# One GpSimd power for two layer norms, with all engines' step orders rewritten, in the last stage of a two-layer kernel

## The chip, the cores and the metric

The kernel runs on one core of a Trainium2 chip. The metric is the device time of one execution in microseconds (us); the time before is the median of 3 runs. A profiled execution gives a trace of the engines: TensorE (PE, with its weight loads apart as PEld), VectorE (DVE), ScalarE (ACT), GpSimd (POOL) and the DMA queues, which SyncE (SP) and GpSimd feed. Each engine executes its own list of instructions in order, and instructions of different engines are tied by semaphores alone.

## The reference

An input of 16 sequences of 256 tokens with 128 channels goes through four residual parts, each behind a layer norm:

```python
x = L0_attn_x
x = x + _L0_attn_ref(_layernorm(x, axis=-1), L0_attn_w_qkv, L0_attn_w_out)
x = x + _L0_ffn_ref(_layernorm(x, axis=-1), L0_ffn_Wr, L0_ffn_W1, L0_ffn_W2)
x = x + _L1_attn_ref(_layernorm(x, axis=-1), L1_attn_W_Q, L1_attn_W_K, L1_attn_W_V)
x = x + _L1_ffn_ref(_layernorm(x, axis=-1), L1_ffn_W_r, L1_ffn_W_k, L1_ffn_W_v, L1_ffn_mu_r, L1_ffn_mu_k)
```

The first part is linear attention within each sequence, the second a top-2 mixture of 8 experts. The last stage of the kernel, which this document is about, computes the end of the second part and the third and fourth part. The third part works within a token:

```python
Q = (input_seq_embs @ W_Q.T).reshape(B, L, H, hd)      # 16 heads of 8; K and V alike
sK = jax.nn.softmax(jnp.swapaxes(K, -1, -2), axis=-1)  # over the heads
tran_V = jnp.einsum('bldh,blhe->blde', sK, V)
out = jnp.einsum('blhd,blde->blhe', jax.nn.softmax(Q, axis=-1), tran_V)
```

The fourth is a gated layer that mixes each token with the one before it:

```python
r = jax.nn.sigmoid(jnp.einsum('btc,dc->btd', xr, W_r))
k_act = jnp.square(jax.nn.relu(jnp.einsum('btc,dc->btd', xk, W_k)))
out = r * jnp.einsum('btc,dc->btd', k_act, W_v)
```

`_layernorm` subtracts the mean and divides by the root of the variance plus 1e-5. The kernel gets that reciprocal root as a power: (variance + eps) to the exponent -0.5.

## The kernel before

All of the token matrix lies in SBUF as X, 128 partitions by 32 tiles of 128 channels. Three stages follow each other: attention and routing, the experts, and the last stage. In the last stage the work is cut into B = 16 steps t of one sequence (two tiles, 256 tokens). The helper `run_steps(count, stages)` writes each engine's list: a stage function with its lag is called once per outer step, in the order in which the pairs stand, with t = outer step minus lag. So the order of the pairs sets the order of an engine within a step, and the lag sets how many steps a stage comes behind; nothing else decides the order.

What one t goes through in the last stage, with the engine and the names used later:

- GpSimd gathers four expert rows for each token (`gather_experts0`, `gather_experts1`, two indirect DMAs each, into one of four buffers e), ScalarE weighs them (`weigh_experts0`, `weigh_experts1`, L593), GpSimd adds them to X (`add_experts`, L423 and L425).
- TensorE transposes X (`turn_x2`, L1006), ScalarE moves the result out of PSUM (`evac_x2`), TensorE projects (`project_v`, L1175, with a column for the mean, and `project_qk`, L1164).
- ScalarE takes the third norm's mean (`center3`, L611), its sums of squares (`squares3`, L577) and the variance (`variance3`, L586). GpSimd makes the power (`rsqrt3`, L433, 128x2). VectorE takes maxima and differences of Q and K (`maxima`, L918 to L928). ScalarE takes the exponentials with the power as their scale (`exps_qk0`, `exps_qk1`, L627).
- VectorE multiplies K and V (`products_kv`, L940, two of 128x1024) and takes the sums and their reciprocals (`sums`, L947 to L963). TensorE adds up over the heads by transposes into PSUM (`sum_heads0`, `sum_heads1`, L1182, 8 each), ScalarE evacuates (`evac_p`), TensorE folds (`fold_heads`, L1201). VectorE multiplies with Q (`products_q0`, `products_q1`, L974), TensorE adds up with X (`sum_channels0`, `sum_channels1`, L1182, 9 each), ScalarE evacuates (`evac_x3`), TensorE transposes back and takes the mean (`turn_x3`, L1227 and L1228).
- ScalarE writes X (`keep_x3`), takes the fourth norm's mean, squares and variance (`center4`, `squares4`, `variance4`, again L577 and L586). GpSimd makes its power (`rsqrt4`, L441, 128x2) and the product of mean and power (nmr, L444). ScalarE applies the norm (`apply4`, L469), TensorE transposes (`turn_y4`), ScalarE evacuates (`evac_y4`).
- TensorE mixes (`mix_rk`, L1241 to L1247), ScalarE does `gate_mix`, TensorE `mix_values` (L1256), VectorE `gate_values` (L992), GpSimd `finish` (L452), and SyncE stores.

Most intermediate tiles have two buffers, used by t modulo 2.

Of the kernel before, what the change touches and what calls it, by code (L numbers as in the profile page):

```python
# [40 lines left out]
def build(nc, x, wa, w1, w2, mu, out):  # L41
# [29 lines left out]
    with ExitStack() as ctx:  # L71
# [126 lines left out]
        spare_c = sb("spare_c", [P, 1])  # L198
        square_sum4 = two("square_sum4", [P, TPB])
# [19 lines left out]
        norm_names = "squares0 squares veps nmean rstd nmr"  # L219
        N3 = {n: sem("c1_" + n) for n in norm_names.split()}  # L220
        N4 = {n: sem("c2_" + n) for n in norm_names.split()}
        xn_stored = [sem(f"xn_stored{i}") for i in range(2)]
# [26 lines left out]
        consts = 17  # L249

# [63 lines left out]
        def _(pool):  # L314
# [105 lines left out]
            def add_experts(t):  # L420
                rows = X[:, bass.ts(t, TPB), :]
                pool.wait_ge(C["weighed"], TPB * K * (t + 1))
                pool.tensor_tensor(rows, rows, e[t % 4][:, :, 0, :], ALU.add).then_inc(C["x2_0"], 1)  # L423
                pool.wait_ge(C["x2_0"], t + 1)
                pool.tensor_tensor(rows, rows, e[t % 4][:, :, 1, :], ALU.add).then_inc(C["x2"], 1)  # L425

            def rsqrt3(t):
                i = t % 2
                pool.wait_ge(N3["veps"], t + 1)
                if t >= 2:  # L430
                    pool.wait_ge(C["qke"], t - 1)
                    pool.wait_ge(C["rks_std"], t - 1)
                pool.tensor_tensor(norm1["rstd"][i][:], norm1["veps"][i][:], neg_half[:], ALU.pow)\  # L433
                    .then_inc(N3["rstd"], 1)
# [12 lines left out]
            def finish(t):  # L447
# [7 lines left out]
                (rsqrt4, 5), (finish, 9), (gather_experts1, 1), (gather_experts0, 0), (rsqrt3, 2), (add_experts, 1)])  # L455
# [3 lines left out]
        def _(act):  # L459
# [121 lines left out]
            def variance(t, nb, norm, square_sums):  # L581
                i = t % 2
                act.wait_ge(norm["squares"], t + 1)
                if t >= 2:
                    act.wait_ge(norm["rstd"], t - 1)
                act.activation(nb["veps"][i][:], square_sums[i][:], ACT.Copy, bias=EPS, scale=1.0 / D)\  # L586
# [29 lines left out]
            def variance3(t):  # L616
                variance(t, norm1, N3, square_sum3)

            def exps_qk(t, n):
# [6 lines left out]
                act.wait_ge(N3["rstd"], t + 1)  # L626
                act.activation(qke[i][:, n, :], qk[i][:, n, :], ACT.Exp, scale=norm1["rstd"][i][:, n:n + 1])\  # L627
# [32 lines left out]
            def variance4(t):  # L660
                variance(t, norm2, N4, square_sum4)

            def apply4(t):
# [4 lines left out]
                normalize(t, N4, norm2, C, "y4", y4, lambda n: X[:, t * TPB + n, :])  # L668
# [4 lines left out]
            def gate_mix(t):  # L673
# [12 lines left out]
                (weigh_experts0, 0), (evac_y4, 4), (center3, 1), (squares3, 1), (variance3, 1), (evac_p, 2),  # L686
                (weigh_experts1, 0), (keep_x3, 3), (center4, 3), (exps_qk0, 1), (squares4, 3), (variance4, 3),
                (gate_mix, 4), (exps_qk1, 1), (evac_x2, 0), (apply4, 3), (evac_x3, 2)])


        @block.vector
        def _(dve):
# [239 lines left out]
            def products_kv(t):  # L932
# [5 lines left out]
                for n in range(TPB):  # L938
                    dve.wait_ge(C["qke" if n else "qke0"], t + 1)
                    dve.tensor_tensor(*outer_kv(i, n), ALU.mult).then_inc(C["p1" if n else "p1_0"], 1)  # L940

            def sums(t):
                i = t % 2
                dve.wait_ge(C["qke"], t + 1)
                eq_ = qke[i][:, :, 0:D].rearrange("p n (h d) -> p n h d", d=HD)
                ek_ = qke[i][:, :, D:].rearrange("p n (h d) -> p n d h", d=HD)
# [5 lines left out]
                dve.reciprocal(rks[i][:], ksum[i][:]).then_inc(C["rks"], 1)  # L952
                dve.wait_ge(C["rqs"], t + 1)
                dve.tensor_tensor(qn0[i][:].rearrange("p n (h d) -> p n h d", d=HD), eq_,
                                  rqs[i][:].unsqueeze(3).to_broadcast([P, TPB, HEADS, HD]), ALU.mult)\
                    .then_inc(C["qn0"], 1)
                dve.wait_ge(C["rks"], t + 1)
                dve.tensor_tensor(rks_std[i][:], rks[i][:],
                                  norm1["rstd"][i][:].unsqueeze(2).to_broadcast([P, TPB, HD]), ALU.mult)\
                    .then_inc(C["rks_std"], 1)  # L960
                dve.wait_ge(C["qn0"], t + 1)
# [25 lines left out]
            def gate_values(t):  # L987
# [9 lines left out]
                (products_q0, 2), (products_q1, 2), (products_kv, 1), (sums, 1), (maxima, 0), (gate_values, 5)])  # L997
# [3 lines left out]
        def _(pe):  # L1001
# [248 lines left out]
            def mix_values(t):  # L1250
# [10 lines left out]
                (mix_rk, 4), (sum_channels0, 2), (turn_x2, 0), (sum_channels1, 2), (sum_heads0, 1), (turn_y4, 3),  # L1261
                (project_v, 0), (project_qk, 0), (sum_heads1, 1), (mix_values, 5), (turn_x3, 2), (fold_heads, 1)])
# [29 lines left out]
```

## Time and profile before

| what | value |
|---|---|
| median of 3 runs | 401.36 us (401.13 to 401.87) |
| profiled execution, its time | 401.8 us |
| profiled execution, its span (first to last instruction) | 399.9 us |
| mean granted TensorE clock | 0.920 of full speed |
| busy shares of the span: PE, DVE, ACT, POOL | 84%, 77%, 67%, 59% |
| first gather of the last stage | 223.59 us from the start of the span |

The table's busy shares are averages over three stages with different limits. The page's chain of waits follows the work back from the last instruction, the timeline prints instructions in order of time, and the view of stretches gives each engine's busy time between two points. Times in the trace are from the start of the span. A record's duration is not its pitch: instructions of one engine overlap at their ends by some tens of nanoseconds, on TensorE by more, so differences of starts are used where a group's cost is wanted. TensorE writes two records for each of these fp32 matrix products.

### The profile page before, as it was taken

The page shows a single profiled execution, that of the slowest core. Times are in us where ns is not written, and L with a number is a line of the kernel's source. Part 1 is how long each engine was busy: PE and PEld are TensorE (multiplying, and loading weights), DVE is VectorE, ACT ScalarE, POOL GpSimd, SP SyncE. Part 2 cuts the span into 40 slices and gives each one's busy share as a digit, 9 for nine tenths or more (in the row PEclk, how much of TensorE's full clock was granted, in tenths as well). Part 3 has the DMA queues.
Part 4 walks back from the last instruction along what each step waited for, and adds up shares of the span by engine and source line. Part 5 has one row for each costly group of instructions (what it writes and reads, how often), then busy time and mean ns, then how long its engine had stood idle before and what let it go on. Part 6 is the DMA issues. An engine that isn't in the chain of part 4 may idle for free.

```text
span 399.9 us, 7353 instructions
## 1 busy us (share of the span) xinstructions
PE 334.9 (84%) x2180; PEld 295.3 (74%) x2180; DVE 306.0 (77%) x722; ACT 268.9 (67%) x781; POOL 235.3 (59%) x379
## 2 busy tenths in 40 slices
PE   2799999636469999999998038899999999999971
PEld 1589999515248888888886027799999989999961
DVE  2699998789338988889875028999999999999900
ACT  3579898540058787877875044788888888877750
POOL 7356663530577666666500487688888888883331
PEclk9999999955569999999999668999999999999986
DMA  4012211130211335442411111111111111110010
GB/s 157 27 30 80 64 45 41 40 118 2 79 52 54 99 114 151 125 143 90 125 54 52 52 39 35 26 35 37 32 40 41 39 49 49 45 49 15 15 46 33
DMA packets 15942, 24.20 MB, mean 61 GB/s; under 512 B 3488, under 2 KB 9632, under 8 KB 15904
## 3 DMA queue, kind: packets, MB, share of 16 engines
q1 hardware_dynamic: 11808, 15.35, 11.7%
q0 software_dynamic: 4096, 8.40, 8.2%
q8 instruction: 18, 0.29, 0.3%
q14 instruction: 20, 0.16, 0.1%
HBM read 15.34 MB, written 8.39 MB: 59 GB/s over the span
## 4 chain that ended last, share of the span: by engine, by line
PE 69%; POOL 9%; DVE 8%; issue 7%; ACT 3%; DMA 2%; POOLq 0%; DVEq 0%; ACTq 0%; SPq 0%
PE psum L1182 15%; PE psum L1116 4%; PE psum L1118 4%; PE psum L1117 4%; PE psum L1131 3%; PE psum L1129 3%; PE psum L1130 3%; PE psum L1164 3%; PE psum L1006 3%; POOL e L409 2%; PE psum L1175 2%; PE psum L1039 2%; PE psum L1241 2%; POOL rstd L357 2%; PE psum L1201 2%
## 5 line engine op out<-in xcount | busy, mean ns | idle before, releaser
L395 POOL DMA_INDIRECT xg<-xn_dram,SIDX x64 | 64.0, 999 | 50.5 <-DVE SIDX L843 19.6
L409 POOL DMA_INDIRECT e<-eo_dram,EIDX x64 | 62.5, 977 | 42.4 <-DMA eo_dram<-eo 25.4
L1182 PE MATMUL psum<-ident,p 128*128 128x128 f32 x512 | 64.9, 275 | 0.0
L1182 PEld LDWEIGHTS psum<-ident,p 128*128 128x128 f32 x512 | 58.4, 142 | 2.0 <-DVE p L940 0.2
L883 DVE TENSOR_TENSOR hlo<-h,hhi 128x512 fp32r<-128x512 f32 x64 | 43.5, 688 | 20.3 <-ACT hhi L559 19.9
L557 ACT ACTIVATE h<-psum 128x512 f32<-128x512 f32 x64 | 37.7, 589 | 18.8 <-PE psum L1118 18.0
L559 ACT ACTIVATE hhi<-h 128x512 fp32r<-128x512 f32 x64 | 40.5, 633 | 2.0
L974 DVE TENSOR_TENSOR p<-qn,psum 128x1024 f32<-128x1024 f32 x32 | 37.6, 1218 | 4.9 <-PE psum L1201 4.9
L940 DVE TENSOR_TENSOR p<-qke,psum 128x1024 f32<-128x1024 f32 x32 | 38.1, 1215 | 2.2 <-ACT qke L627 2.2
L593 ACT ACTIVATE e<-e,GW 128x128 f32<-128x128 f32 x64 | 22.0, 395 | 15.5 <-DMA e<-eo_dram,EIDX 15.0
L1116 PE MATMUL psum<-xhi,W1hi 128*128 128x512 f32 x64 | 26.2, 409 | 2.8 <-DVE xlo L876 2.8
L1129 PE MATMUL psum<-hhi,W2hi 128*128 128x512 f32 x64 | 26.3, 411 | 0.0
L1117 PE MATMUL psum<-xlo,W1hi 128*128 128x512 f32 x64 | 25.8, 403 | 0.0
L1118 PE MATMUL psum<-xhi,W1lo 128*128 128x512 f32 x64 | 25.7, 402 | 0.0
L577 ACT ACTIVATE scratch<-X,nmean 128x128 f32<-128x128 f32 x64 | 25.0, 393 | 0.7
L1131 PE MATMUL psum<-hhi,W2lo 128*128 128x512 f32 x64 | 25.0, 391 | 0.0
L1130 PE MATMUL psum<-hlo,W2hi 128*128 128x512 f32 x64 | 25.0, 391 | 0.0
L350 POOL TENSOR_SCALAR veps<-mv 128x2 f32<-128x2 f32 x32 | 7.2, 225 | 29.3 <-DVE mv L703 28.3
L547 ACT ACTIVATE xhi<-psum 128x512 fp32r<-128x512 f32 x16 | 9.3, 583 | 22.1 <-PE psum L1104 22.0
L357 POOL TENSOR_TENSOR rstd<-veps,neg_half 128x2 f32<-128x2 f32 x32 | 22.5, 704 | 0.0
L441 POOL TENSOR_TENSOR rstd<-veps,neg_half 128x2 f32<-128x2 f32 x16 | 11.2, 701 | 14.9 <-ACT veps L586 14.9
L627 ACT ACTIVATE qke<-qk,rstd 128x256 f32<-128x256 f32 x32 | 16.0, 506 | 5.4 <-POOL rstd L433 4.3
(183 smaller groups left out, 972.6 us busy)
## 6 DMA issues: line engine op xcount, KB each, us to landing
eo_dram<-eo SPq DMA_DIRECT2D x16, 256.0 KB, 2.4
X<-x SPq DMA_DIRECT2D x16, 128.0 KB, 2.5
xn_dram<-xm SPq DMA_DIRECT2D x16, 128.0 KB, 1.7
W1s<-w SPq DMA_DIRECT2D x8, 256.0 KB, 3.8
W2s<-w SPq DMA_DIRECT2D x8, 256.0 KB, 4.4
out<-fin SPq DMA_DIRECT2D x16, 128.0 KB, 1.7
xg<-xn_dram,SIDX POOLq DMA_INDIRECT x64, 2.7
e<-eo_dram,EIDX POOLq DMA_INDIRECT x64, 2.6
```

Source lines behind the costliest of these rows:

```text
L395: pool.indirect_dma_start(xg[i][:, j, :], None, xn_dram, bass.IndirectOffsetOnAxis(ap=SIDX[:, t * G + j:t * G + j + 1], axis=0))\
L409: pool.indirect_dma_start(e[t % 4][:, n, c, :], None, eo_dram, bass.IndirectOffsetOnAxis(ap=EIDX[:, j:j + 1], axis=0))\
L557: act.activation(h[f][:], bank[2 + f], ACT.Gelu).then_inc(F["h"], 1)
L559: act.activation(hhi[i][:, f, :], h[f][:], ACT.Copy).then_inc(F["hhi"], 1)
L883: dve.tensor_tensor(hlo[i][:, f, :], h[f][:], hhi[i][:, f, :].bitcast(F32), ALU.subtract)\
L940: dve.tensor_tensor(*outer_kv(i, n), ALU.mult).then_inc(C["p1" if n else "p1_0"], 1)
L974: dve.tensor_tensor(p2[n][:].rearrange("p (d h e) -> p d h e", h=HEADS, d=HD), qn[i][:, n, :].rearrange("p (h d) -> p d h", d=HD).unsqueeze(3)
L1116: pe.matmul(bank[2 + f], hi, xhi[i][:], start=True, stop=False)
L1117: pe.matmul(bank[2 + f], hi, xlo[i][:], start=False, stop=False)
L1118: pe.matmul(bank[2 + f], lo, xhi[i][:], start=False, stop=True).then_inc(F["h_ps"], 1)
L1129: pe.matmul(bank[6], hi, hhi[i][:, f, :], start=(f == 0), stop=False)
L1182: ins = pe.matmul(dst, part, ident[:], start=(j == 0), stop=(j == len(parts) - 1), is_transpose=True)
```

## The change

The two tiles veps and rstd of both norms become pairs of rows in shared tiles, `veps_both` and `rstd_both` (128 x 2 x 2, two buffers each). GpSimd computes one power on 128x4 elements for the third norm of t and the fourth norm of t-2. For the first two t it has the third norm alone, and behind the last t the fourth norm alone, 128x2 each. One semaphore, `norms_done`, tells that a power is there.

```diff
+            def rsqrt_both(t):
+
+                i = t % 2
+                norms = slice(0 if t < B else 1, 2 if t >= 2 else 1)
+                if t < B:
+                    pool.wait_ge(N3["veps"], t + 1)
+                    if t >= 2:
+                        pool.wait_ge(C["qke"], t - 1)
+                        pool.wait_ge(C["rks_std"], t - 1)
+                if t >= 2:
+                    pool.wait_ge(N4["veps"], t - 1)
+                if t >= 4:
+                    pool.wait_ge(C["y4"], t - 3)
+                pool.tensor_tensor(rstd_both[i][:, norms], veps_both[i][:, norms], neg_halves[:, norms], ALU.pow)\
+                    .then_inc(norms_done, 1)
+
             def rsqrt3(t):
...
+                rsqrt_both(t)
 
             def rsqrt4(t):
                 i = t % 2
-                pool.wait_ge(N4["veps"], t + 1)
+                if t + 2 >= B:
+                    rsqrt_both(t + 2)
+                pool.wait_ge(norms_done, t + 3)
                 if t >= 2:
                     pool.wait_ge(C["y4"], t - 1)
-                pool.tensor_tensor(norm2["rstd"][i][:], norm2["veps"][i][:], neg_half[:], ALU.pow)\
-                    .then_inc(N4["rstd"], 1)
-                pool.wait_ge(N4["rstd"], t + 1)
-                pool.tensor_tensor(norm2["nmr"][i][:], norm2["nmean"][i][:], norm2["rstd"][i][:], ALU.mult)\
+                pool.wait_ge(N4["nmean"], t + 1)
+                pool.tensor_tensor(norm2["nmr"][i][:], norm2["nmean"][i][:], rstd_both[i][:, 1], ALU.mult)\
                     .then_inc(N4["nmr"], 1)
```

`add_experts` is cut into `add_first` and `add_second`, `products_kv` into one stage per tile, and `sums` into `sums`, `norm_q0`, `norm_k` and `norm_q`. The lists of four engines are written in a new order. Lags of one engine against another carry over only by the semaphores, so a lag that is one less on GpSimd does not by itself start a stage earlier.

```diff
             run_steps(B, [
-                (rsqrt4, 5), (finish, 9), (gather_experts1, 1), (gather_experts0, 0), (rsqrt3, 2), (add_experts, 1)])
+                (add_second, 2), (gather_experts0, 1), (gather_experts1, 0), (rsqrt3, 2), (rsqrt4, 4),
+                (finish, 8), (add_first, 1)])
...
             run_steps(B, [
-                (weigh_experts0, 0), (evac_y4, 4), (center3, 1), (squares3, 1), (variance3, 1), (evac_p, 2),
-                (weigh_experts1, 0), (keep_x3, 3), (center4, 3), (exps_qk0, 1), (squares4, 3), (variance4, 3),
-                (gate_mix, 4), (exps_qk1, 1), (evac_x2, 0), (apply4, 3), (evac_x3, 2)])
+                (exps_qk0, 2), (apply4, 4), (exps_qk1, 2), (weigh_experts1, 0), (gate_mix, 5), (evac_x3, 3),
+                (evac_y4, 4), (evac_x2, 1), (evac_p, 2), (keep_x3, 3), (center4, 3), (center3, 1), (squares4, 3),
+                (squares3, 1), (variance4, 3), (variance3, 1), (weigh_experts0, 0)])
...
             run_steps(B, [
-                (products_q0, 2), (products_q1, 2), (products_kv, 1), (sums, 1), (maxima, 0), (gate_values, 5)])
+                (gate_values, 5), (products_q0, 1), (maxima, 0), (products_q1, 1), (products_kv0, 0),
+                (products_kv1, 0), (sums, 0), (norm_q0, 0), (norm_k, 0), (norm_q, 0)])
...
             run_steps(B, [
-                (mix_rk, 4), (sum_channels0, 2), (turn_x2, 0), (sum_channels1, 2), (sum_heads0, 1), (turn_y4, 3),
-                (project_v, 0), (project_qk, 0), (sum_heads1, 1), (mix_values, 5), (turn_x3, 2), (fold_heads, 1)])
+                (mix_rk, 4), (sum_channels0, 2), (mix_values, 5), (sum_channels1, 2), (turn_y4, 3),
+                (sum_heads0, 1), (turn_x2, 0), (sum_heads1, 1), (turn_x3, 2), (project_v, 0), (fold_heads, 1),
+                (project_qk, 0)])
```

GpSimd's list in the middle of the last stage, before, from `finish` of one step to `finish` of the next:

```order
L452 TENSOR_TENSOR fin<-rkv,X 128x256
L409 DMA e<-eo_dram,EIDX 128x128 x4
L433 TENSOR_TENSOR rstd<-veps,neg_half 128x2
L423 TENSOR_TENSOR X<-X,e 128x256
L425 TENSOR_TENSOR X<-X,e 128x256
L441 TENSOR_TENSOR rstd<-veps,neg_half 128x2
L444 TENSOR_TENSOR nmr<-nmean,rstd 128x2
L452 TENSOR_TENSOR fin<-rkv,X 128x256
```

The same place in the changed kernel:

```order
L469 TENSOR_TENSOR fin<-rkv,X 128x256
L427 TENSOR_TENSOR X<-X,e 128x256
L432 TENSOR_TENSOR X<-X,e 128x256
L413 DMA e<-eo_dram,EIDX 128x128 x4
L447 TENSOR_TENSOR rstd_both<-veps_both,neg_half 128x4
L461 TENSOR_TENSOR nmr<-nmean,rstd_both 128x2
L469 TENSOR_TENSOR fin<-rkv,X 128x256
```

Two powers of 128x2 have become one of 128x4, which stands where the third norm's power stood, behind the gathers; both additions have moved behind it and `finish`.

TensorE's list in a middle step, before, from the second `sum_channels` to `fold_heads` (L1182 with p is `sum_heads` or `sum_channels`, L1006 with y is `turn_y4`, L1256 is `mix_values`, L1227 and L1228 are `turn_x3`; the 16 are `sum_channels1` and `sum_heads0` in a row):

```order
L1182 MATMUL psum<-ident,X 128x128
L1182 MATMUL psum<-ident,p 128x128 x16
L1006 MATMUL psum<-ident,y 128x128 x2
L1175 MATMUL psum<-WC,x2T 128x129 x2
L1164 MATMUL psum<-WC,x2T 128x256 x2
L1182 MATMUL psum<-ident,p 128x128 x8
L1256 MATMUL psum<-W,ka 128x128 x2
L1227 MATMUL psum<-WC,x3T 128x1
L1228 MATMUL psum<-ident,x3T 128x128
L1227 MATMUL psum<-WC,x3T 128x1
L1228 MATMUL psum<-ident,x3T 128x128
L1201 MATMUL psum<-fold,pT 128x64 x2
```

The same in the changed kernel:

```order
L1225 MATMUL psum<-ident,p 128x128 x8
L1049 MATMUL psum<-ident,y 128x128 x2
L1225 MATMUL psum<-ident,p 128x128 x8
L1049 MATMUL psum<-ident,X 128x128 x2
L1225 MATMUL psum<-ident,p 128x128 x8
L1270 MATMUL psum<-WC,x3T 128x1
L1271 MATMUL psum<-ident,x3T 128x128
L1270 MATMUL psum<-WC,x3T 128x1
L1271 MATMUL psum<-ident,x3T 128x128
L1218 MATMUL psum<-WC,x2T 128x129 x2
L1244 MATMUL psum<-fold,pT 128x64 x2
L1207 MATMUL psum<-WC,x2T 128x256 x2
```

Both projections stood ahead of the second `sum_heads`; now `project_v` stands behind it and `turn_x3`, and `project_qk` behind `fold_heads`. `mix_values` went to an earlier place in the step and `turn_x2` to a later one.

ScalarE's list in a middle step of the changed kernel, from the end of one step's `keep_x3` to the next step's `gate_mix` (L672 and L629 are the means of the fourth and third norm, L595 the squares, L604 the variances, L645 the exponentials, L688 `apply4`):

```order
L481 ACTIVATE X<-psum 128x256
L672 ACTIVATE nmean<-psum 128x2
L629 ACTIVATE nmean<-psum 128x2
L595 ACTIVATE scratch_1,square_sum<-X,nmean 128x128 x4
L604 ACTIVATE veps_both<-square_sum 128x2 x2
L611 ACTIVATE e<-e,GW 128x128 x2
L645 ACTIVATE qke<-qk,rstd_both 128x256
L688 ACTIVATE y<-X,nmr,rstd_both 128x128 x2
L645 ACTIVATE qke<-qk,rstd_both 128x256
L611 ACTIVATE e<-e,GW 128x128 x2
```

The squares of both norms, two pairs that stood apart before, now follow each other, with both variances right behind them, and `apply4` stands between the two exponentials.

## Rows read from the trace of the kernel before

**Rows 1.** The page's head

```profile
span 399.9 us, 7353 instructions
```

**Rows 2.** Stretches: length, busy PE, PEld, DVE, ACT, POOL (records), clock, DMA, GB/s

```profile
299.60:308.34 8.74, 8.74 (x75) 8.45 (x73) 8.38 (x17) 7.44 (x27) 7.30 (x10) 1.00 0.17 47
335.48:344.62 9.14, 9.03 (x74) 8.44 (x73) 8.44 (x17) 7.55 (x30) 7.69 (x11) 1.00 0.16 43
```

**Rows 3.** The chain in order of time, starts of sum_channels0: start, us, what

```profile
299.60 0.98 PE psum L1182 x9
...
308.34 0.98 PE psum L1182 x9
...
362.90 0.98 PE psum L1182 x9
```

**Rows 4.** Timeline of POOL, one step: start, duration, instruction, idle before

```profile
310.68 1.03 POOL L409 DMA_INDIRECT e<-eo_dram,EIDX  x1 [0.16 <-issue]
...
315.56 0.73 POOL L433 TENSOR_TENSOR rstd<-veps,neg_half 128x2 f32<-128x2 f32 x1
316.27 0.72 POOL L423 TENSOR_TENSOR X<-X,e 128x256 f32<-128x256 f32 x1
...
318.00 0.70 POOL L441 TENSOR_TENSOR rstd<-veps,neg_half 128x2 f32<-128x2 f32 x1 [0.20 <-ACT veps L586]
318.78 0.20 POOL L444 TENSOR_TENSOR nmr<-nmean,rstd 128x2 f32<-128x2 f32 x1
...
319.82 1.03 POOL L409 DMA_INDIRECT e<-eo_dram,EIDX  x1 [0.16 <-issue]
```

**Rows 5.** Timeline of PE, one step

```profile
285.22 0.67 PE L1175 MATMUL psum<-WC,x2T 128*128 128x129 f32 x4
285.73 1.03 PE L1164 MATMUL psum<-WC,x2T 128*128 128x256 f32 x4
286.59 1.04 PE L1182 MATMUL psum<-ident,p 128*128 128x128 f32 x8
287.46 0.61 PE L1256 MATMUL psum<-W,ka 128*128 128x128 f32 x4
287.91 0.28 PE L1227 MATMUL psum<-WC,x3T 128*128 128x1 f32 x2
...
288.49 0.56 PE L1201 MATMUL psum<-fold,pT 128*128 128x64 f32 x4
288.88 0.65 PE L1241 MATMUL psum<-y4T,W 128*128 128x256 f32 x2
```

**Rows 6.** Timeline of the drain: keep_x3, squares4 and power of t = 15

```profile
382.58 0.38 ACT L463 ACTIVATE X<-psum 128x256 f32<-128x256 f32 x1 [0.99 <-PE psum L1228]
...
383.12 0.40 ACT L577 ACTIVATE scratch<-X,nmean 128x128 f32<-128x128 f32 x1
...
384.31 0.70 POOL L441 TENSOR_TENSOR rstd<-veps,neg_half 128x2 f32<-128x2 f32 x1 [4.23 <-ACT veps L586]
```

**Rows 7.** Timeline of the fill, t = 0 and 1

```profile
238.04 0.91 ACT L627 ACTIVATE qke<-qk,rstd 128x256 f32<-128x256 f32 x2 [1.07 <-DVE qk L928]
238.67 2.35 DVE L940 TENSOR_TENSOR p<-qke,psum 128x1024 f32<-128x1024 f32 x2 [0.67 <-ACT qke L627]
...
239.95 1.90 PE L1182 MATMUL psum<-ident,p 128*128 128x128 f32 x8
...
244.06 0.42 DVE L918 TENSOR_REDUCE qmax<-psum 128x32 f32<-128x256 f32 x1 [0.82 <-PE psum L1164]
...
245.06 0.41 DVE L928 TENSOR_TENSOR qk<-psum,kmax 128x256 f32<-128x256 f32 x1
...
245.37 0.66 PE L1201 MATMUL psum<-fold,pT 128*128 128x64 f32 x4 [0.47 <-ACT pT L463]
...
246.06 2.35 DVE L974 TENSOR_TENSOR p<-qn,psum 128x1024 f32<-128x1024 f32 x2 [0.59 <-PE psum L1201]
...
248.33 2.34 DVE L940 TENSOR_TENSOR p<-qke,psum 128x1024 f32<-128x1024 f32 x2
```

More of the change, by code:

```diff
@@ L198, in build @@
         spare_c = sb("spare_c", [P, 1])
+        veps_both = two("veps_both", [P, 2, TPB])
+        rstd_both = two("rstd_both", [P, 2, TPB])
         square_sum4 = two("square_sum4", [P, TPB])
@@ L218, in build @@
         N2 = {n: sem("a2_" + n) for n in norm_names.split()}
-        norm_names = "squares0 squares veps nmean rstd nmr"
+        norm_names = "squares0 squares veps nmean nmr"
         N3 = {n: sem("c1_" + n) for n in norm_names.split()}
         N4 = {n: sem("c2_" + n) for n in norm_names.split()}
+        norms_done = sem("norms_done")
         xn_stored = [sem(f"xn_stored{i}") for i in range(2)]
@@ L249, in build @@
         consts = 17
+        neg_halves = neg_half[:].unsqueeze(1).to_broadcast([P, 2, TPB])
         def outer_kv(i, n):
@@ L418, in gather_experts1, with add_first @@
                 gather_experts(t, 1)
-            def add_experts(t):
+            def add_first(t):
                 rows = X[:, bass.ts(t, TPB), :]
@@ L579, in squares, with variance @@
                         .then_inc(norm["squares0" if n == 0 else "squares"], 1)
-            def variance(t, nb, norm, square_sums):
-                i = t % 2
+            def variance(t, which, norm, square_sums):
                 act.wait_ge(norm["squares"], t + 1)
+                used = t - 1 if which == 0 else t + 1
                 if t >= 2:
-                    act.wait_ge(norm["rstd"], t - 1)
-                act.activation(nb["veps"][i][:], square_sums[i][:], ACT.Copy, bias=EPS, scale=1.0 / D)\
+                    act.wait_ge(norms_done, used)
+                act.activation(veps_both[t % 2][:, which], square_sums[t % 2][:], ACT.Copy, bias=EPS, scale=1.0 / D)\
                     .then_inc(norm["veps"], 1)
@@ L616, in variance3 @@
             def variance3(t):
-                variance(t, norm1, N3, square_sum3)
+                variance(t, 0, N3, square_sum3)
             def exps_qk(t, n):
@@ L660, in variance4 @@
             def variance4(t):
-                variance(t, norm2, N4, square_sum4)
+                variance(t, 1, N4, square_sum4)
             def apply4(t):
@@ L667, in apply4 @@
                     act.wait_ge(C["y4T_ps"], t - 1)
-                normalize(t, N4, norm2, C, "y4", y4, lambda n: X[:, t * TPB + n, :])
+                i = t % 2
+                for n in range(TPB):
+                    act.activation(y4[i][:, n, :], X[:, t * TPB + n, :], ACT.Identity,
+                                   scale=rstd_both[i][:, 1, n:n + 1], bias=norm2["nmr"][i][:, n:n + 1])\
+                        .then_inc(C["y40" if n == 0 else "y4"], 1)
             def evac_y4(t):
@@ L930, in maxima, with products_kv @@
                                   ALU.subtract).then_inc(C["qk"], 1)
-            def products_kv(t):
+            def products_kv(t, n):
                 i = t % 2
@@ L937, in products_kv, with products_kv0, products_kv1 @@
                     dve.wait_ge(C["pT_ps"], t - 1)
-                for n in range(TPB):
-                    dve.wait_ge(C["qke" if n else "qke0"], t + 1)
-                    dve.tensor_tensor(*outer_kv(i, n), ALU.mult).then_inc(C["p1" if n else "p1_0"], 1)
+                dve.wait_ge(C["qke" if n else "qke0"], t + 1)
+                dve.tensor_tensor(*outer_kv(i, n), ALU.mult).then_inc(C["p1" if n else "p1_0"], 1)
+            def products_kv0(t):
+                products_kv(t, 0)
+            def products_kv1(t):
+                products_kv(t, 1)
             def sums(t):
@@ L945, in sums @@
                 eq_ = qke[i][:, :, 0:D].rearrange("p n (h d) -> p n h d", d=HD)
+                if t >= 2:
+                    dve.wait_ge(C["qn0"], t - 1)
+                    dve.wait_ge(C["rks_std"], t - 1)
                 ek_ = qke[i][:, :, D:].rearrange("p n (h d) -> p n d h", d=HD)
```

26 lines of the change are left out of this document (15 added, 11 removed).

## The prediction, made before the changed kernel ran

> **What bounds the kernel now.** I read the stretches of the last stage first. In a step of 8.74 us TensorE is busy for all 8.74 us at full clock [rows 2], so there TensorE is the bound, and no order of the same matrix products can make the step shorter. In a later step the stretch is 9.14 us and TensorE is busy for 9.03 [rows 2]. So I read the starts of `sum_channels0` in the chain: 8.74 us from 299.60 to 308.34, then six steps that take 54.56 us up to 362.90, 9.09 each [rows 3]. Against six steps of 8.74 (52.44) they lose **2.12 us**.
>
> The reason is in GpSimd's timeline. From one step's first gather (310.68) to the next one's (319.82) lie 9.14 us [rows 4], and the four gathers, two powers, two additions, the small product and `finish` fill them, with only fixed gaps of 0.16 to 0.3 us between them. This is GpSimd's own cycle, and its start at 308 fits: `finish` has joined the list by then, and the earlier steps had some slack to use up. The page's 59% for GpSimd does not show this, because issuing gathers counts less than it occupies. So in these steps the bound is GpSimd, with TensorE only 0.4 us below.
>
> **The power.** Removed per step are one start-to-start of a power, 315.56 to 316.27, 0.71 us, and one fixed gap of about 0.1 us (part of the 0.20 ahead of the other power) [rows 4]. If the power on 128x4 took as long as the one on 128x2, GpSimd's cycle would be 9.14 - 0.78 = 8.36 us, below TensorE's 8.74. The trace has no power of 128x4. Its price lies between 0.70 us (all of the 0.70 is fixed) and 1.21 us: a product on 128x2 takes 0.20 [rows 4], so the two elements of the power cost up to 0.70 - 0.20 = 0.50 more, and four would cost 0.20 + 2 x 0.50 = 1.21 with rounding. For elements as such the rows say almost nothing is due: an addition on 128x256 takes 0.72 against the 0.20 for 128x2, 2 ns an element [rows 4]. I take 0.90 us, a value between, nearer to the flat end because of that row, and keep both ends. At 0.90 the cycle is 8.56, still under 8.74; at 1.21 it is 8.87.
>
> On the power a rule of the Trainium skill speaks against this change. Its page "GPSIMD Engine Reference", section "Instruction dispatch", describes GpSimd's arithmetic as a software loop over the tensor's elements behind a fixed dispatch, so a costly body would be paid once for each element. With additions the trace agrees (2 ns an element, where section 3.1 gives 2.6 cycles at 1.2 GHz); for a power no row here tells the body from the dispatch. By that rule the price would be the 1.21 end, which is the first rival below.
>
> **The steady loops under the new order.** What replaces the removed bound? I walked the new lists with the groups' pitches: `project_v` 0.51 (285.22 to 285.73), `project_qk` 0.86, `sum_heads1` 0.87, `mix_values` 0.45, `turn_x3` 0.58, `fold_heads` 0.39 [rows 5]. The sum of TensorE's groups is unchanged, 8.74.
>
> Loop A, VectorE with TensorE: two `products_q` (2.27, from 246.06 to 248.33), `maxima` between them (1.33: three pitches are 1.00 from 244.06 to 245.06, times four thirds), two `products_kv` (2.27) [rows 7], 0.15 to the release of TensorE, `sum_heads1` 0.87, `turn_x3` 0.58, `project_v` 0.51, `fold_heads` 0.39, 0.17 until its last record ends (288.49 + 0.56 against 288.88) [rows 5]: 8.54 us. It is 0.20 under 8.74. Before, `maxima` did not stand in that loop.
>
> Loop B, through the power, also closes in one step: `products_kv1` of t+1, 0.15, `sum_heads1` 0.87, `turn_x3` of t 0.58, 0.2, `keep_x3` to the power 1.73 (382.58 to 384.31) [rows 6], plus what now stands in between: the third norm's mean, squares and variance. These squares and variance span 1.19 in the drain (383.12 to 384.31) [rows 6]; parts of it overlap, and I take 1.05. Then the power 0.70 and 0.1, the first exponential, 0.63 to its product (238.04 to 238.67), two products 2.27 [rows 7]: 8.28 us. By way of `apply4` between the two exponentials it is about 0.1 longer, 8.38. So loop B has 0.36 us to spare: a power of up to 1.06 us costs nothing in it, one of 1.21 makes it 8.89.
>
> ScalarE is busy 7.44 to 7.55 and VectorE 8.38 to 8.44 of a step [rows 2]; neither gets or loses work. VectorE gets more waits on events that are over (three on the first sum instead of one); they are covered by the 1.1 us product ahead of it, and without that cover I would count 0.05 us each. Gathers keep their place in the cycle and have a ring of four buffers, so I cost their move at nothing; the cover is that a gathered row is weighed more than 1 us after it lands, by my walk of the lists. GpSimd's additions now wait behind the shared power; behind them wait `turn_x2` and the next gathers. Power start plus 0.78, `finish`, and two additions makes x2 ready some 3.3 us later, about 0.7 us ahead of `turn_x2`'s slot.
>
> **Fill.** The first gathers, weighings and additions fall at the same times. TensorE's `sum_heads0` of t = 0 starts at 239.95 and is slow there, 1.90 us for 8 [rows 7], since the clock is still low. Now `turn_x2` and `sum_heads1` follow it directly, and `fold_heads` of t = 0 comes at about 244.5 instead of 245.37 [rows 7]. `products_q0` then starts about 245.1, `maxima` of t = 1 comes before `products_q1`, and `products_kv` of t = 1 starts at 245.1 + 2.27 + 1.33 = 248.7 instead of 248.33 [rows 7]. From this point on both kernels repeat a step, so the fill **loses 0.4 us** (0 to 0.9: half of the steps before the full load could cost 0.1 more by loop A).
>
> **Drain.** Behind the last `products_q` the chain is the same work. `turn_x3` of t = 15 no longer has `mix_values` (0.45) [rows 5] ahead of it after `sum_channels1`, but `apply4` now comes ahead of a `gate_mix`, so `evac_y4` of t = 15 is some 0.3 later. I take a **gain of 0.3 us** (0 to 0.6).
>
> **Sum.** 2.1 - 0.4 + 0.3 = 2.0 us less. The profiled execution took 401.8 us for a span of 399.9 [rows 1], 0.44 above the median 401.36; the new span is then 397.9 and the median 401.36 - 2.0 = **399.4 us**.
>
> **Rivals.**
>
> The power is paid per element, 1.21 us. Then loop B is 8.89 and GpSimd's cycle 8.87, and the 13 or 14 steps with a 128x4 power cost 0.15 more than 8.74: 14 x 0.15 = 2.1 us, all of the gain. The time is 401.5 us, within 0.2%. For it speaks that a power costs 0.50 more than a product on the same two elements; against it that nothing else on GpSimd costs anything for two more elements. This rival I give 0.25.
>
> Loop A becomes the bound. It holds four products and `maxima` in VectorE's order and five hand-overs, and I have it at 8.54 us. If the hand-overs and TensorE's place cost 0.5 us more than my pitches say, it is 9.1, and all 15 steps pay 0.36: 5.4 us less the 2.0 gained, so 404.8 us. It makes the kernel slower by over 0.2% from 8.93 us a step. For it: before, VectorE already stood 0.3 us idle a step for `fold_heads`, and the new loop has `maxima` inside; against it: every pitch in it was measured in the full step. I give it 0.15.
>
> GpSimd was not what stretched the six steps, or the new waits bring the same 0.4 us back at another place: then only fill and drain change, 401.4 us. 0.05.
>
> **How the numbers follow.** The forecast, 399.4 with its own range 398.3 to 400.6, gets 0.55. "Same" is within 0.8 us of 401.36, about what a measurement of this kernel can tell from no change. Faster: 0.55 and a part of the first rival (a power of 1.1 us loses only half), 0.60. Same: the rest of it and the last rival, 0.25. Slower: 0.15. The range reaches from 398.2 (drain and fill at their good ends) to 402.8, which holds the per-element power with its bounds and the small half of loop A's case.
>
> **What would show it.** Right: one power row of 128x4 a step, under 1.06 us; starts of `sum_channels0` 8.74 us apart from the fifth step to the last; TensorE without idle there; gaps on GpSimd ahead of the shared power, waiting for ScalarE's variance; `products_kv` of t = 1 near 248.7. Wrong: a power of 1.2 us and steps of 8.9 with ScalarE's exponentials waiting for GpSimd (first rival), or TensorE waiting for VectorE's products at `sum_heads` with VectorE never idle (second). A stretched fill beyond 1 us would break the sum as well.

## The result, and the profile after

| what | before | changed |
|---|---|---|
| median, on the same chips | 402.56 us (18 runs) | 399.84 us (397.71 to 402.61, 18 runs) |
| ratio to before | | 0.9928, 95% interval 0.9909 to 0.9947 |
| profiled execution, span | 399.9 us | 396.4 us |

On the 401.36 us shown before, the ratio is 2.9 us less (2.1 to 3.7). The change is faster, as forecast, and by more than the 2.0 us of the sum. The two profiles differ by 3.5 us. I start with the middle of the stage. The view of stretches of the changed kernel, one late step (columns as in [rows 2]):

```profile
316.58:325.26 8.68, 8.68 (x74) 8.47 (x73) 8.45 (x17) 7.39 (x28) 7.37 (x10) 1.00 0.18 49
```

TensorE is busy for the whole step, now also where it was not before (9.14 us and 9.03 busy, [rows 2]), and the step is 8.68 us long, not 8.74. GpSimd's timeline in the same place answers to [rows 4]:

```profile
319.32 1.03 POOL L413 DMA_INDIRECT e<-eo_dram,EIDX  x1 [0.16 <-POOL X L432]
...
324.33 1.05 POOL L447 TENSOR_TENSOR rstd_both<-veps_both,neg_half 128x4 f32<-128x4 f32 x1
325.45 0.19 POOL L461 TENSOR_TENSOR nmr<-nmean,rstd_both 128x2 f32<-128x2 f32 x1
325.60 0.73 POOL L469 TENSOR_TENSOR fin<-rkv,X 128x256 f32<-128x256 f32 x1
326.29 0.73 POOL L427 TENSOR_TENSOR X<-X,e 128x256 f32<-128x256 f32 x1
...
327.99 1.02 POOL L413 DMA_INDIRECT e<-eo_dram,EIDX  x1 [0.17 <-POOL X L432]
...
333.01 1.04 POOL L447 TENSOR_TENSOR rstd_both<-veps_both,neg_half 128x4 f32<-128x4 f32 x1 [0.19 <-ACT veps_both L604]
```

One power a step, with GpSimd waiting for the variance ahead of the second one. `keep_x3` of the same step starts 2.55 us ahead of the power at 324.33:

```profile
321.78 0.38 ACT L481 ACTIVATE X<-psum 128x256 f32<-128x256 f32 x1
```

The groups of lines of the changed kernel (busy, mean ns, idle before) give the price that the trace of before could not:

```profile
L447 POOL TENSOR_TENSOR rstd_both<-veps_both,neg_half 128x4 f32<-128x4 f32 x14 | 14.6, 1042 | 14.4 <-ACT veps_both L604 14.4
L447 POOL TENSOR_TENSOR rstd_both<-veps_both,neg_half 128x2 f32<-128x2 f32 x4 | 2.9, 717 | 12.0 <-ACT veps_both L604 12.0
```

1.04 us for four elements, 0.72 for two. TensorE's timeline in a late step, against [rows 5]:

```profile
321.01 0.28 PE L1270 MATMUL psum<-WC,x3T 128*128 128x1 f32 x2
...
321.58 0.61 PE L1218 MATMUL psum<-WC,x2T 128*128 128x129 f32 x4
322.03 0.56 PE L1244 MATMUL psum<-fold,pT 128*128 128x64 f32 x4
322.42 1.08 PE L1207 MATMUL psum<-WC,x2T 128*128 128x256 f32 x4
323.34 0.59 PE L1284 MATMUL psum<-y4T,W 128*128 128x256 f32 x2
323.77 0.59 PE L1285 MATMUL psum<-y4T,WP 128*128 128x256 f32 x2
```

`project_v` takes 0.45 us from start to start instead of 0.51, `project_qk` 0.92 instead of 0.86, and L1284 0.43, where its counterpart L1241 took 0.49 (288.88 to 289.37). Two groups gained 0.06 us by their new places and one lost 0.06; that is the 0.06 by which the step is under 8.74.

Fill and drain, from VectorE's, ScalarE's and TensorE's timelines (`products_kv` of t = 1 and of t = 15; then `keep_x3`, `turn_x3` and the last `mix_rk` of t = 15):

```profile
248.47 2.34 DVE L961 TENSOR_TENSOR p<-qke,psum 128x1024 f32<-128x1024 f32 x2
...
369.72 2.34 DVE L961 TENSOR_TENSOR p<-qke,psum 128x1024 f32<-128x1024 f32 x2
...
379.53 0.35 PE L1270 MATMUL psum<-WC,x3T 128*128 128x1 f32 x2 [0.69 <-ACT y4T L481]
...
380.38 0.38 ACT L481 ACTIVATE X<-psum 128x256 f32<-128x256 f32 x1 [0.99 <-PE psum L1271]
...
385.22 0.70 PE L1284 MATMUL psum<-y4T,W 128*128 128x256 f32 x2 [0.61 <-ACT y4T L481]
```

The same places in the kernel before (not among the rows above), with the clock of the drain from its stretches:

```profile
372.14 2.34 DVE L940 TENSOR_TENSOR p<-qke,psum 128x1024 f32<-128x1024 f32 x2
...
381.73 0.35 PE L1227 MATMUL psum<-WC,x3T 128*128 128x1 f32 x2
...
387.29 1.20 PE L1241 MATMUL psum<-y4T,W 128*128 128x256 f32 x2
```

```profile
387.90:389.90 2.00, 2.00 (x8) 1.73 (x7) 0.06 (x1) 0.00 (x0) 0.72 (x1) 0.50 0.10 33
```

And the changed kernel's stretches in its drain:

```profile
384.40:386.40 2.00, 1.39 (x8) 1.08 (x7) 0.00 (x0) 0.77 (x3) 0.77 (x2) 1.00 0.38 131
```

All measured from each trace's own first gather (223.59 before, 223.49 after), the 3.5 us divide so: `products_kv` of t = 1 is 0.24 later (24.98 against 24.74), that of t = 15 is 2.32 earlier (146.23 against 148.55), `turn_x3` of t = 15 is 2.10 earlier (156.04 against 158.14), and the end of the span 3.4 earlier. So the steps gave 2.56, the fill took 0.24, the way from `products_kv` to `turn_x3` at the end took 0.22, and behind that 1.30 came from the drain. The last goes with the clock: in the profile before, the granted clock was 0.50 in the drain, 1.2 GHz, and the two parts of L1241 took 1.20 us; in the profile after it was 1.00, 2.4 GHz, and they took 0.70. TensorE had waited 2.1 us in the drain of the one and 1.7 us in that of the other. The experiments below bear this out: where the clock stayed at 1.00, the way from the last `turn_x3` to the end of the span was 16.8 us with the lists of before (16.6 with a cheap power in it) and 16.9 with those of the changed kernel, so the new lists do not shorten it.

One reading of the rows of before has to be put right here, since it says what the bound was. The 0.20 us ahead of the fourth norm's power in [rows 4] is no fixed gap: that row names ScalarE's variance. ScalarE's timeline beside it:

```profile
316.41 0.51 ACT L627 ACTIVATE qke<-qk,rstd 128x256 f32<-128x256 f32 x1 [0.84 <-POOL rstd L433]
...
317.72 0.20 ACT L586 ACTIVATE veps<-square_sum 128x2 f32<-128x2 f32 x1
```

The first exponential waits for the third norm's power (it starts 0.12 us behind its end), the fourth norm's squares and variance are queued behind that exponential, and the fourth norm's power starts 0.08 us behind the variance. So the 9.14 us are a loop of two engines: power, exponential, squares, variance, power, `finish`, gathers and power again. GpSimd's two additions run beside ScalarE's part and end 0.20 us ahead of the second power. GpSimd's work alone is an estimated 9.0 us: 9.14 less these 0.20, and 0.08 that stands between dependent operations such as the two additions. So both would have passed TensorE's 8.74, and the change takes a power out of both.

### The profile page after: what moved, and what is told of

Same layout as the page of the kernel before. It is cut to its first block, busy times and chain, and to the rows that moved or that the text cites. A ratio compares the mean times of both kernels' runs of the same rounds, so it can differ in the third digit from the quotient of the medians.

```text
span 396.4 us, 7415 instructions
## 1 busy us (share of the span) xinstructions
PE 330.9 (83%) x2180; PEld 294.2 (74%) x2180; DVE 305.3 (77%) x722; ACT 265.4 (67%) x781; POOL 230.7 (58%) x365
## 4 chain that ended last, share of the span: by engine, by line
PE 64%; DVE 11%; issue 10%; POOL 8%; ACT 4%; DMA 2%; POOLq 0%; DVEq 0%; ACTq 0%; SPq 0%
PE psum L1225 13%; PE psum L1159 4%; PE psum L1160 4%; PE psum L1161 4%; PE psum L1173 3%; PE psum L1174 3%; PE psum L1172 3%; PE psum L1207 3%; PE psum L1049 3%; PE psum L1082 2%; POOL rstd L361 2%; PE psum L1218 2%; PE psum L1147 2%; PE psum L1183 2%; DVE p L1016 2%
## 5 line engine op out<-in xcount | busy, mean ns | idle before, releaser
L399 POOL DMA_INDIRECT xg<-xn_dram,SIDX x64 | 65.1, 1017 | 49.1 <-DVE SIDX L865 19.6
L1225 PE MATMUL psum<-ident,p 128*128 128x128 f32 x512 | 67.9, 277 | 3.4 <-DVE p L961 3.4
L1016 DVE TENSOR_TENSOR p<-qn,psum 128x1024 f32<-128x1024 f32 x32 | 38.8, 1215 | 5.1 <-PE psum L1244 4.9
L447 POOL TENSOR_TENSOR rstd_both<-veps_both,neg_half 128x4 f32<-128x4 f32 (+1 forms) x18 | 17.5, 970 | 26.5 <-ACT veps_both L604 26.4
L595 ACT ACTIVATE scratch<-X,nmean 128x128 f32<-128x128 f32 x64 | 24.9, 391 | 0.2
L645 ACT ACTIVATE qke<-qk,rstd_both 128x256 f32<-128x256 f32 x32 | 15.9, 502 | 13.0 <-POOL rstd_both L447 10.5
L361 POOL TENSOR_TENSOR rstd<-veps,neg_half 128x2 f32<-128x2 f32 x32 | 22.7, 709 | 0.0
```

Of the source, the lines that this page charges most:

```text
L399: pool.indirect_dma_start(xg[i][:, j, :], None, xn_dram, bass.IndirectOffsetOnAxis(ap=SIDX[:, t * G + j:t * G + j + 1], axis=0))\
L1016: dve.tensor_tensor(p2[n][:].rearrange("p (d h e) -> p d h e", h=HEADS, d=HD), qn[i][:, n, :].rearrange("p (h d) -> p d h", d=HD).unsqueeze(3)
L1225: ins = pe.matmul(dst, part, ident[:], start=(j == 0), stop=(j == len(parts) - 1), is_transpose=True)
```

## The experiments

Steps are read as distances between the starts of `turn_x3` (whose first matmul has one column) in TensorE's timeline. Each run has its ratio to the kernel before on the same chip.

**A cheap power in the kernel before.** The edit:

```diff
-                pool.tensor_tensor(norm2["rstd"][i][:], norm2["veps"][i][:], neg_half[:], ALU.pow)\
+                pool.tensor_tensor(norm2["rstd"][i][:], norm2["veps"][i][:], neg_half[:], ALU.mult)\
```

> The kernel before with the fourth norm's power replaced by a product on the same 128x2 elements; the reciprocal root of that norm is left out, all else stays. Theory (GpSimd's cycle of 9.14 us stretches six steps): the cycle falls by 0.70 - 0.20 = 0.50 to 8.64 us, under TensorE's 8.74, so all starts of sum_channels0 are 8.74 us apart to the end and the kernel is about 2.1 us faster than before (ratio 0.995). Rival (another engine stretched those steps): they stay near 9.1 us and the time changes by less than 0.4 us.

Measured: 398.92 us, ratio 0.9909 (0.9882 to 0.9936). From t = 3 to t = 13 the steps are 8.74 or 8.75 us; the ones ahead of and behind that are those of before. `turn_x3` of t = 15 starts at 379.31, 156.03 us behind the first gather at 223.28, so 2.11 us earlier than before, where 2.12 was expected. Its stretch shows TensorE full where it was at 9.14 us:

```profile
322.55:331.30 8.75, 8.75 (x75) 8.46 (x74) 8.36 (x17) 7.69 (x29) 7.17 (x11) 1.00 0.16 46
```

The rival falls: the loop through GpSimd's two powers had stretched the six steps. The run does not tell whether GpSimd's work alone or its loop with ScalarE was the bound, since the product shortens both by 0.50 us; the rows above do. The median moved by more than 2.1 us (2.6 to 4.7). The profile shows 2.11, and behind that 1.6 from the drain, where the clock stayed at 1.00 this time.

**Two powers in the new order.** The pair stands where the one stood, all else is the changed kernel:

```diff
-                pool.tensor_tensor(rstd_both[i][:, norms], veps_both[i][:, norms], neg_halves[:, norms], ALU.pow)\
-                    .then_inc(norms_done, 1)
+                    pool.tensor_tensor(rstd_both[i][:, 0], veps_both[i][:, 0], neg_half[:], ALU.pow)\
+                        .then_inc(third_done, 1)
+                    pool.tensor_tensor(rstd_both[i][:, 1], veps_both[i][:, 1], neg_half[:], ALU.pow)\
+                        .then_inc(norms_done, 1)
```

> The changed kernel with its orders kept, but with two powers of 128x2 one behind the other in the place of the one of 128x4. Theory (the merge pays for the new orders): the pair takes 1.42 us instead of 1.04, GpSimd's own cycle rises from about 8.56 to 8.94 and the loop through the power by as much, so the steps from the third on are 8.9 to 9.1 us instead of 8.68, 3.5 to 5.5 us more than the changed kernel, 0.5 to 2.5 us slower than before. Rival (the orders alone make the gain, the merge is not needed): steps stay at 8.68 us and the time is that of the changed kernel.

Measured: 403.07 us, ratio 1.0018 (0.9992 to 1.0044), steps of 8.92 us from the third on, two of 8.98 and 9.01 among them. In a late step GpSimd has no idle time beyond its gaps ahead of gathers (328.07 to 336.99 is 8.92), in an early one, where `finish` is not yet in its list, it has:

```profile
274.39 0.72 POOL L449 TENSOR_TENSOR rstd_both<-veps_both,neg_half 128x2 f32<-128x2 f32 x1 [0.66 <-ACT veps_both L611]
...
283.31 0.72 POOL L449 TENSOR_TENSOR rstd_both<-veps_both,neg_half 128x2 f32<-128x2 f32 x1 [0.65 <-ACT veps_both L611]
...
328.07 0.73 POOL L449 TENSOR_TENSOR rstd_both<-veps_both,neg_half 128x2 f32<-128x2 f32 x1
328.78 0.69 POOL L451 TENSOR_TENSOR rstd_both<-veps_both,neg_half 128x2 f32<-128x2 f32 x1
...
336.99 0.72 POOL L449 TENSOR_TENSOR rstd_both<-veps_both,neg_half 128x2 f32<-128x2 f32 x1
```

With two powers the new orders gain nothing that can be measured. They lose from the first step (8.89 us, against 8.57 in the changed kernel), and the early steps are 8.92 us although GpSimd waits 0.65 us for the variance in each. So it is not GpSimd's own cycle that counts from the beginning, but loop B, the one through the power. One thing in this run counts against the pair more than need be: the exponential waits for `norms_done`, so for both powers, though it needs the first alone. That wait is 0.7 us of loop B. What two powers cost in these orders without it was not run; GpSimd's own cycle in the late steps, some 8.9 us, would remain.

**The merge in the old order.** The lists of before with the shared power; the first exponential had to go behind the variance:

```diff
-                (weigh_experts1, 0), (keep_x3, 3), (center4, 3), (exps_qk0, 1), (squares4, 3), (variance4, 3),
+                (weigh_experts1, 0), (keep_x3, 3), (center4, 3), (squares4, 3), (variance4, 3), (exps_qk0, 1),
```

> The shared power of 128x4 with the orders of the kernel before, except that the first exponential of t stands behind the fourth norm's variance of t-2 instead of ahead of its squares, since the shared power waits for that variance. Theory A (freeing GpSimd is what counts): GpSimd's cycle is 9.14 - 0.78 + 0.34 = 8.70 us, under 8.74, and the kernel is 2.1 us faster than before by the merge alone. Theory B (the new orders are needed to fit the power into the loop): the first exponential now comes behind squares and power, about 1.8 us later than before, and VectorE's products wait for it, so that steps are over 9.1 us and the kernel is slower than before by 2 us or more.

Measured: 426.55 us, ratio 1.0583 (1.0524 to 1.0642), theory B and by far more than its 2 us. Products start 10.3 us apart (292.78, 303.12, 313.46), and two steps take 12.6. Its waits from 270 to 360 us (engine, line, waited for: total, times, longest) name the path:

```profile
POOL rstd_both L451 <- ACT veps_both L607: 25.0, 9, 4.9
...
PE psum L1052 <- POOL X L432: 14.4, 9, 2.1
ACT qke L648 <- POOL rstd_both L451: 12.7, 9, 1.4
DVE p L964 <- ACT qke L648: 10.0, 9, 1.6
```

GpSimd stands at the power until the fourth norm's variance is there, and the additions to X are queued behind it, so `turn_x2` (L1052) waits too. Merging moves the wait of the fourth norm ahead of everything of the third. The old lists do not bring that variance in time, the new ones do; whether a smaller reordering would was not tried.

**Wider powers.** The tiles have three or four rows instead of two; two or four elements more are constants.

```diff
-        veps_both = two("veps_both", [P, 2, TPB])
+        veps_both = two("veps_both", [P, 4, TPB])
```

> The changed kernel with the shared power widened to 128x8; the four elements more are constants that nobody reads. If the power costs 0.17 us for each element above a fixed part (0.72 for 2, 1.04 for 4), it takes 1.72 us. GpSimd's cycle is then 9.24 us and the loop through the power, if it was at 8.72 or below with 1.04, at most 9.40: steps of 9.2 to 9.4 us, 14 of them, 7 to 10 us more than the changed kernel. If the loop had more than 0.6 us to spare, only GpSimd's own 9.24 shows.

> The changed kernel with the shared power widened to 128x6, the two more elements constants that nobody reads. GpSimd's own cycle was 9.12 us with the power of 128x8 (1.67 us), so it is 8.49 with the power of 128x4 and 8.81 with 1.36 us for 128x6. Theory (GpSimd's cycle is the bound as soon as it passes TensorE's 8.68): steps of 8.81 us, 1.7 us more than the changed kernel. Rival (another loop through the power has already less than 0.3 us to spare): steps above 8.9 us.

Measured: 405.85 us, ratio 1.0081 (1.0053 to 1.0109), steps of 9.12 us, one of 9.22, for 128x8; 402.08 us, ratio 1.0002 (0.9975 to 1.0030), steps of 8.81 us, two of 8.85 and 8.88 among them, for 128x6. The powers, 128x8 first:

```profile
L451 POOL TENSOR_TENSOR rstd_both<-veps_both,neg_half 128x8 f32<-128x8 f32 x14 | 23.4, 1670 | 12.7 <-ACT veps_both L608 12.4
```

```profile
L451 POOL TENSOR_TENSOR rstd_both<-veps_both,neg_half 128x6 f32<-128x6 f32 x14 | 19.0, 1358 | 12.5 <-ACT veps_both L608 12.3
```

0.72, 1.04, 1.36 and 1.67 us for 2, 4, 6 and 8 elements: 0.40 fixed and 0.16 for each. With 128x8 the steps are under the 9.2 to 9.4 that I expected, and the run is 6 us above the changed kernel by their ratios, not 7 to 10. The 8.81 for 128x6 was met to the hundredth, but not for the reason that I gave, GpSimd's own cycle; that run is 3.0 us above the changed kernel by the ratios, where 1.7 was expected, and 2.0 in the profile up to `turn_x3` of t = 15. GpSimd's timeline with 128x8, early steps:

```profile
274.20 1.68 POOL L451 TENSOR_TENSOR rstd_both<-veps_both,neg_half 128x8 f32<-128x8 f32 x1 [0.65 <-ACT veps_both L608]
...
283.32 1.67 POOL L451 TENSOR_TENSOR rstd_both<-veps_both,neg_half 128x8 f32<-128x8 f32 x1 [0.65 <-ACT veps_both L608]
```

The step is 9.12 us here too, with GpSimd idle for 0.65 of it. Here the bound is loop B, and a late step shows its hand-overs behind a power that ends at 319.79 + 1.67 = 321.46:

```profile
321.58 0.51 ACT L649 ACTIVATE qke<-qk,rstd_both 128x256 f32<-128x256 f32 x1 [1.32 <-POOL rstd_both L451]
...
322.22 2.40 DVE L965 TENSOR_TENSOR p<-qke,psum 128x1024 f32<-128x1024 f32 x2 [0.45 <-ACT qke L649]
```

ScalarE starts 0.12 us behind the power and VectorE 0.13 behind the exponential, in every step from t = 2 on, with 128x8 and 128x6 alike; in the changed kernel VectorE mostly starts 0.22 behind it, because it is not yet free. So loop B is 9.12 with 128x8, 8.81 with 128x6 and 9.12 - 0.63 = 8.49 us in the changed kernel, 0.19 under TensorE's 8.68; it passes that at a power of 1.23 us. In the late steps with 128x8 GpSimd works without a gap as well, so its own cycle is at most 9.12 there and at most 8.49 in the changed kernel, where its 8.68 us hold 0.19 of idle time.

**One more operation on VectorE.**

```diff
+                dve.tensor_reduce(qmax_more[i][:], q_, AX.X, ALU.max).then_inc(more, 1)
                 dve.tensor_reduce(qmax[i][:], q_, AX.X, ALU.max).then_inc(C["qmax"], 1)
```

> The changed kernel with one more maximum over the heads of Q on VectorE in each step (0.33 us by its pitch, read by nobody), inside the loop of the two products_q, maxima, the two products_kv, sum_heads1, turn_x3, project_v and fold_heads. Theory (that loop is 8.54 us long and would be the next bound): steps of 8.87 us, 0.19 above 8.68, 2.5 to 3 us more in all. Rival (the loop is shorter than I added up, and VectorE's own work, 8.45 us, is what counts): 8.45 + 0.33 = 8.78 us, or less.

Measured: 403.64 us, ratio 1.0049 (1.0021 to 1.0077), steps of 8.90 us throughout, where the loop's sum said 8.87 and VectorE's own work 8.78. TensorE's timeline has the gap: `mix_values` at 301.25 needs 0.44, but `sum_channels1` starts 0.61 behind it.

```profile
301.25 0.61 PE L1302 MATMUL psum<-W,ka 128*128 128x128 f32 x4
301.86 0.33 PE L1228 MATMUL psum<-ident,X 128*128 128x128 f32 x1
```

TensorE stalls at `sum_channels1`, which waits for the second `products_q`, and loop A has its hand-over at `sum_heads1`, which waits for the second `products_kv`. The weight loads show both, with the products that they wait for:

```profile
300.59 1.21 DVE L1019 TENSOR_TENSOR p<-qn,psum 128x1024 f32<-128x1024 f32 x1
301.86 0.14 PEld L1228 LDWEIGHTS psum<-ident,X 128*128 128x128 f32 x1 [0.19 <-DVE p L1019]
...
301.72 2.35 DVE L964 TENSOR_TENSOR p<-qke,psum 128x1024 f32<-128x1024 f32 x2
304.12 0.89 PEld L1228 LDWEIGHTS psum<-ident,p 128*128 128x128 f32 x8
```

Either load starts 0.05 us behind the end of its product (0.12 and 0.15 in the changed kernel). So two loops close in the same 8.90 us: loop A, and one that I had not added up, with `sum_channels1`, `turn_y4`, `sum_heads0` and `turn_x2` in the place of the two `products_kv`. Both hold the added maximum, so both are about 8.57 us in the changed kernel (8.90 - 0.33), and a tenth of a microsecond is all that VectorE can take more. By the ratios the run is 4.9 us above the changed kernel, where I expected 2.5 to 3; up to `turn_x3` of t = 15 its profile is 3.6 above.

**mix_values at another place.**

```diff
-                (mix_rk, 4), (sum_channels0, 2), (mix_values, 5), (sum_channels1, 2), (turn_y4, 3),
+                (mix_rk, 4), (sum_channels0, 2), (sum_channels1, 2), (turn_y4, 3),
                 (sum_heads0, 1), (turn_x2, 0), (sum_heads1, 1), (turn_x3, 2), (project_v, 0), (fold_heads, 1),
-                (project_qk, 0)])
+                (project_qk, 0), (mix_values, 4)])
```

> The changed kernel with mix_values of t taken from between the two sum_channels of step t+5 and put at the end of step t+4, behind project_qk. Theory (a group whose weight loads take 0.2 us costs 0.06 us more where it follows the 0.11 us transposes or the 0.1 us folds, and the changed kernel has one such boundary less than before, 8.68 against 8.74 us a step; this order has one less again): steps of 8.62 us, about 0.7 us less in all than the changed kernel, since GpSimd's own cycle of 8.5 us leaves room. Rival (the 0.06 us came from something else, or VectorE's loop ends first at 8.68): steps stay at 8.68 us.

Measured: 400.27 us, ratio 0.9946 (0.9925 to 0.9967), steps of 8.68 us with TensorE busy for all of them. The theory falls in this form: `mix_values` takes 0.45 us at its new place and took 0.44 at the old one, behind the transposes of `sum_channels0`. What is left is what the rows say: groups with 129 or 256 moving columns cost 0.06 us more right behind `turn_y4` or `fold_heads` (three such places, one less in the new order) and not behind the others. Why, stays open.

**Transposes in the drain's wait**, in the kernel before and in the changed one, beside which the changed kernel ran again:

```diff
             def turn_y4(t):
+                if t == B - 1:
+                    pe.wait_ge(C["x2T"], B)
+                    for _ in range(12):
+                        pe.transpose(bank[0][:, 0:P], ident[:], ident[:])
```

> The kernel before with 12 transposes of the identity, read by nobody, ahead of turn_y4 of t = 15, where TensorE has waited some 2 us. Theory (part of the 3.5 us between the two profiles is TensorE's clock, which fell in the drain of the profile before, 0.50 to 0.74, and not in that of the changed kernel): the clock stays at 1.00 in the drain, the last mix_rk takes 2.0 us instead of 3.2, and the median falls by 0.5 to 1.3 us although work is added. Rival (the clock in the drain does not depend on what TensorE does there): no change, or 0.2 us slower.

> The same 12 transposes in the changed kernel, whose profile showed no fall of the clock in the drain while other executions of it may have one. Theory: up to 1 us faster in the median than the changed kernel, and less scatter; against the changed kernel's profile, no change. Rival: no change in the median.

> The changed kernel itself, on the same chip as the three others, so that they can be compared with it. Steps of 8.68 us and a ratio to the kernel before of 0.991 to 0.995, as in the first measurement.

Measured, in this order: 402.05 us, ratio 0.9980 (0.9957 to 1.0003); 398.99 us, 0.9911 (0.9879 to 0.9943); 399.86 us, 0.9931 (0.9905 to 0.9958). In the profiles of all three the clock is 1.00 up to the last matmul. In the run on the kernel before the drain from `turn_x3` to the end of the span is 16.8 us (382.00 to 398.8) instead of 18.2. But neither median differs clearly from its own kernel's, and the clock stayed up in six of the ten profiles without the transposes (it fell in those of the kernel before, of the two powers, of 128x6 and of the added maximum), so that they hold it up is not shown. The changed kernel's gain repeats, with steps of 8.68 us.

## Why the prediction was right, and where it was off

- **GpSimd's cycle of 9.14 us was the bound in six steps, worth 2.12 us.** The steps, the engine and the size are right: 2.11 with the cheap power. The path is not: it leads through ScalarE's exponential, squares and variance, and the 0.20 us that I counted among the fixed gaps is GpSimd's wait for them. For that reason the new cycle was too long as well: 8.36 us and the 0.34 of the larger power are 8.70, and it is at most 8.49.
- **The power.** I took 0.90 us of 0.70 to 1.21; it is 1.04. I went near the flat end because an addition costs only 2 ns an element, and a power costs 0.16 us. The upper end was too high since I took the product's 0.20 us as the power's fixed part, and it is 0.40. The loop over the elements behind a dispatch that the Trainium skill's "GPSIMD Engine Reference", section "Instruction dispatch", describes fits these rows. The change lives on the fixed part alone: 2 x 0.72 - 1.04 = 0.40.
- **Loop B, through the power.** Mis-sized: I had 8.38 us at a power of 0.70, so 8.72 at 1.04. It is 8.49. The term is the 1.05 us for the third norm's mean, squares and variance between `keep_x3` and the power: 2.55 us (321.78 to 324.33) less 1.73 leaves 0.82. For the same reason the first rival was weaker than I made it: at 1.21 us loop B would be 8.66 and nothing lost.
- **Loop A, the rival that ends slower.** 8.54 us in my sum, about 8.57 by the run, beside a second loop of the same length that I had missed. Neither became the bound, but by 0.1 us only.
- **"No order can make the step shorter than 8.74."** Wrong: 8.68. Ten or so steps of it make the 0.44 us that the steps gave beyond 2.12, less 0.05 in each of the first three, which are longer than before.
- **Fill -0.4, drain +0.3.** Measured -0.24 (-0.04 in the second profile of the changed kernel), and -0.22 up to `turn_x3` of t = 15. I had looked at `mix_values` ahead of it and missed that it waits for `evac_y4` of t = 14, 0.69 us, as both use one PSUM bank. The drain had the wrong sign.
- **The clock in the drain, 1.30 us between the two profiles,** was not in the sum. It is in the difference of the profiles and not all in the difference of the medians.

With these, 2.56 - 0.24 - 0.22 = 2.10 us is the change's own share in the profiles, and the sum said 2.0. That they agree to 0.1 is luck in part: the 0.44 us of the shorter steps, which I had ruled out, make up for a drain that I had 0.5 us too good. The ratio says 2.9, with 2.1 as the lower end; what lies between is not explained by a run. The profiles show two things that vary from one execution to the next. One is the clock in the drain. The other is the start of the last stage: the first gather comes between 223.1 and 225.7 us, and at 223.49 and 225.68 in the two profiles of the changed kernel, whose spans differ by 2.0. For the first speaks that the mean granted clock of an execution was 0.919 or 0.920 in most of the kernel before, as in its profile, and 0.923 or more in most of the changed kernel. Whether the change makes the fall of the clock rarer stays open.

## What to carry to other kernels

Look for a loop that fills the step through an engine whose busy share is the lowest of all: shortening it was worth 2.1 us here, and replacing the suspected operation by a cheap one shows the ceiling in a single run. Such a run does not tell an engine's own cycle from a loop through several engines; for that, look whether the engine idles in the slow step, and what each operation starts right behind. Merging two small operations saves only their fixed part and ties their inputs together, which here cost 23 us until the engines' orders were written for it. Before relying on such an order, measure how far the next loops are away; here TensorE, VectorE's two loops and the loop through the power lay within 0.2 us of each other.

## What the runs showed of the hardware

- A power on GpSimd costs 0.40 us and 0.16 for each element of a partition (2 to 8 elements), against 0.20 us for a product on two.
- The same matrix products took 8.74 or 8.68 us by their order alone, with TensorE never idle.
- An operation that another engine released started a nearly constant time behind the end of what it waited for: 0.12 us from GpSimd's power to ScalarE's exponential, 0.13 from that to VectorE's product, 0.08 to 0.12 from ScalarE's variance to GpSimd's power, 0.05 from VectorE's product to TensorE's weight load. A longer distance means that the loop is not the bound there.
- After a wait of 1.7 to 2.1 us in the drain TensorE's granted clock was 0.50 in some profiles and 1.00 in others of nearly the same schedule (0.60 and 0.50 in that of the two powers, 1.00 in that of the cheap power). The drain from the last `turn_x3` took 18.2 to 18.5 us in the four profiles where it fell and 16.6 to 17.1 where it did not.
